# Moving a PSUM copy from VectorE to ScalarE, and bias presets from TensorE to VectorE, in a gated edge-message kernel

## The edit

The copy of the segment sums goes to ScalarE, between gate and the next hidden. VectorE presets the bias of three of four chunks in two halves, one after silu has read its half of PSUM, one after the message. The one-hot waits for the segment sums that read its buffer. GpSimd's node add moves ahead of the body's first sum; the first node load is issued ahead of the loop. In the tail, the square root and reciprocal are taken for two groups of nodes at a time, and warming matmuls before and after the loop are redistributed.

```diff
+PRESETS = 3
...
             load_x(0, 3)
+            load_nodes(0)
...
-                wait(sp, x_added, j - 1)
-                load_nodes(j - 1)
+                if j > 1:
+                    sp.wait_ge(x_added, j - 1)
+                    load_nodes(j - 1)
...
-                pool.wait_ge(sums_added, b * (2 * BODY) + 4)
+                wait(pool, sums_added, b * (2 * BODY))
...
             def add(b, s):
                 c = b * BODY + s
+                if s == 0:
+                    add_nodes(b)
                 at = window_starts(c)
                 pool.wait_ge(sums_staged, c + 1)
                 for h in range(2):
-                    if s == 2 and h == 0:
+                    if s == 0 and h == 0:
                         pool.wait_ge(x_added, b + 1)
...
-                if s == 1:
-                    add_nodes(b)
...
                     second(s, silu_ready, gate_ready)
+                if exists(c - 1):
+                    act.wait_ge(seg_done, c)
+                    wait(act, sums_added, c * 2 - 4)
+                    act.activation(staged[(s - 1) % 2][:, :, :], p_first[(s - 1) % 2][:, :, 0:WINDOW], ACT.Copy)\
+                       .then_inc(sums_staged, 1)
                 if exists(c + 2):
...
-            def preset(biased):
-
-                dve.tensor_copy(p_second[0][:, :, :, :], bias_two[:, :, :].rearrange("p k (o d) -> p k o d", o=1)
-                                .broadcast_to([P, 2, 2 * TILES, D])).then_inc(biased, 1)
+            def preset(s, o, biased):
+
+                dve.tensor_copy(p_second[s % 2][:, o, :, :], bias_two[:, o, :].rearrange("p (k d) -> p k d", k=1)
+                                .broadcast_to([P, 2 * TILES, D])).then_inc(biased, 1)
...
-                if exists(c) and s % 2 == 0:
+                if exists(c):
+                    presets = (s + 2) % BODY < PRESETS and exists(c + 2)
+                    if presets:
+                        dve.wait_ge(silu_ready, c + 1)
+                        preset(s, 0, biased)
                     gated(c, s)
-                if exists(c - 1):
-                    dve.wait_ge(seg_done, c)
-                    wait(dve, sums_added, c * 2 - 4)
-                    dve.tensor_copy(staged[(s - 1) % 2][:, :, :], p_first[(s - 1) % 2][:, :, 0:WINDOW])\
-                       .then_inc(sums_staged, 1)
-                if exists(c) and s % 2 == 1:
-                    gated(c, s)
-                if s % 2 == 0 and exists(c) and exists(c + 2):
-                    preset(biased)
+                    if presets:
+                        preset(s, 1, biased)
...
+                    wait(dve, seg_done, c)
                     hot(s + 1, rel[:, bass.ds(c + 1, 1), :], onehot_ready)
...
-                for o in range(2 if s % 2 else 0):
+                for o in range(2 if s % BODY >= PRESETS else 0):
...
                     sums_of(c, s)
-                    if s % 2 == 0:
-                        pe.wait_ge(biased, j * (BODY // 2) + (s // 2 + 2))
+                    if (s + 2) % BODY < PRESETS:
+                        pe.wait_ge(biased, presets(j, s + 2))
                     pe.wait_ge(gate_ready, c + 1)
                     second(s + 2, second_done)
```

More of the change, by code:

```diff
@@ L32 @@
 assert FINALS * FINAL == BLOCKS and CHUNKS % BODY == 0 and CHUNKS <= HALF
-assert BLOCKS == CHUNKS // BODY
+assert BLOCKS == CHUNKS // BODY and FINALS % 2 == 0 and DIRECT == 2
 def build(nc, x_nodes, x_edges, dst_firsts, dst_tiles, first_weights, second_weights, b_first, b_second, out):
@@ L358, in _ @@
                 if not is_direct(f):
-                    pool.wait_ge(rstd_ready, f + 1)
+                    pool.wait_ge(rstd_ready, f // 2 + 1)
                     pool.wait_ge(y_copied, copies(f))
@@ L413, in _ @@
                            .then_inc(y_copied, 1)
-                if f:
-                    cols = slice((f - 1) * FINAL, f * FINAL)
+                if f and f % 2 == 0:
+                    cols = slice((f - 2) * FINAL, f * FINAL)
                     act.wait_ge(summed, f)
@@ L451, in step @@
                     dve.wait_ge(second_warm, 1)
-                    preset(biased)
+                    for k in range(2):
+                        for o in range(2):
+                            preset(k, o, biased)
                     dve.wait_ge(dst_t_in, 16)
@@ L456, in step @@
                     dve.wait_ge(iota_ready, 1)
-                if exists(c) and s % 2 == 0:
-                    gated(c, s)
-                if exists(c - 1):
-                    dve.wait_ge(seg_done, c)
-                    wait(dve, sums_added, c * 2 - 4)
-                    dve.tensor_copy(staged[(s - 1) % 2][:, :, :], p_first[(s - 1) % 2][:, :, 0:WINDOW])\
-                       .then_inc(sums_staged, 1)
-                if exists(c) and s % 2 == 1:
-                    gated(c, s)
-                if s % 2 == 0 and exists(c) and exists(c + 2):
-                    preset(biased)
+                if exists(c):
[3 more added lines that the diff above has]
+                        preset(s, 0, biased)
+                    gated(c, s)
+                    if presets:
+                        preset(s, 1, biased)
                 if s == 3 and exists(c + 1):
@@ L531, in chunk_work @@
                 dve.wait_ge(w_gate, c + 1)
-                preset(w_biased)
+                for o in range(2):
+                    preset(0, o, w_biased)
                 message(0, w_msg)
@@ L550, in before @@
                 dve.wait_ge(sums_added, HALVES)
-                preset(w_biased)
+                for o in range(2):
+                    preset(0, o, w_biased)
                 dve.sem_inc(w_added, 1)
                 dve.sem_inc(w_target, 1)
-            sweep(dve, chunk_work, [(w_target, 3 + WINDOWS), (w_biased, 1), (w_msg, 1), (w_onehot, WINDOWS),
+            sweep(dve, chunk_work, [(w_target, 3 + WINDOWS), (w_biased, 2), (w_msg, 1), (w_onehot, WINDOWS),
                                     (w_half, WINDOWS), (w_added, WINDOWS)], before,
@@ L563, in variance, with inverse, direct @@
                 dve.tensor_reduce(stat[:, 0, cols], sq[f % 2][:, :, :], AX.X, ALU.add).then_inc(summed, 1)
-            def inverse(f):
-                cols = slice(f * FINAL, (f + 1) * FINAL)
-                dve.wait_ge(std_ready, f + 1)
+            def inverse(n):
+                cols = slice(2 * n * FINAL, (2 * n + 2) * FINAL)
+                dve.wait_ge(std_ready, n + 1)
                 dve.reciprocal(stat[:, 2, cols], stat[:, 1, cols]).then_inc(rstd_ready, 1)
-                if is_direct(f):
-                    dve.wait_ge(rstd_ready, f + 1)
-                    norm(dve, f, folded(f).rearrange("p (b d) -> p b d", d=D), direct_normed)
+            def direct(f):
+                dve.wait_ge(rstd_ready, f // 2 + 1)
+                norm(dve, f, folded(f).rearrange("p (b d) -> p b d", d=D), direct_normed)
             for f in range(FINALS + 1):
@@ L575, in _ @@
                     variance(f)
-                if f:
-                    inverse(f - 1)
+                if f and f % 2 == 0:
+                    inverse(f // 2 - 1)
+                    direct(f - 1)
         @block.tensor
@@ L588, in _ @@
             pe.wait_ge(warm_rows_ready, 1)
-            for o in range(2):
-                warm = pe.matmul(p_second[0][:, o, :, :].rearrange("p t d -> p (t d)"), warm_rows[:, :],
+            for n in range(4):
+                warm = pe.matmul(p_second[n // 2][:, n % 2, :, :].rearrange("p t d -> p (t d)"), warm_rows[:, :],
                                  warm_rows[:, :].rearrange("p (o n) -> p o n", o=1).broadcast_to([P, TILES, P]),
@@ L594, in _ @@
             warm.then_inc(second_warm, 1)
-            keep_warm(6)
+            keep_warm(4)
             pe.wait_ge(w1_in, 16)
@@ L639, in segment, with presets @@
                 last.then_inc(seg_done, 1)
+            def presets(j, s):
+                return j * (2 * PRESETS) + 2 * (s // BODY * PRESETS + s % BODY + 1)
             def begin():
@@ L645, in begin @@
                         if c == 2:
-                            pe.wait_ge(bias_ones_ready, 5)
-                            pe.wait_ge(bias_step, 8)
                             pe.wait_ge(w2_in, 16)
-                            pe.wait_ge(biased, 1)
                         pe.wait_ge(hidden_ready, c - 1)
+                        pe.wait_ge(biased, presets(0, c - 2))
                         second(c - 2, second_done)
@@ L664, in _ @@
             begin()
+            pe.wait_ge(bias_ones_ready, 5)
+            pe.wait_ge(bias_step, 8)
             with pe.Fori(0, CHUNKS // BODY - 1) as j:
@@ L685, in _ @@
                 if s < 2:
-                    if s == 0:
-                        pe.wait_ge(biased, CHUNKS // 2)
+                    if (s + 2) % BODY < PRESETS:
+                        pe.wait_ge(biased, presets(CHUNKS // BODY - 1, s + 2))
                     pe.wait_ge(gate_ready, c + 1)
@@ L694, in chunk_work @@
                 pe.wait_ge(w_hidden, c + 1)
```

(5 more changed lines are left out.)

## The computation

```python
h = silu(e @ W1 + b1);  h = silu(h @ W2 + b2)
g = silu(e @ G1 + g1);  g = sigmoid(g @ G2 + g2)
summed = segment_sum(h * g, dst, num_segments=12500)
out = layernorm(x + (x + summed))
```

## The kernel as it stood

| | before |
|---|---|
| time, median of 3 runs | 980.12 us (980.04 to 980.87) |
| profiled execution: time / span | 980.61 us / 978.5 us |
| PE busy | 962.2 us (98%) |
| DVE busy | 838.8 us (86%) |
| ACT busy | 835.1 us (85%) |
| POOL busy | 369.0 us (38%) |
| chain that ended last | PE 96%, DVE 1%, POOL 1%, issue 1% |
| bias matmuls (L617) | 784, 84.1 us busy, 377 ns each |
| ACT silu waits for PE second layer (L625) | 125.2 us over 392 times |
| granted TensorE clock, 20 to 960 us | 1.00 |

### Profiler output for the unedited kernel

How to read it: one execution, slowest core, us unless ns; L and a number is a source line. 1 busy time by engine, 2 the same in 40 slices (tenths; PEclk the granted TensorE clock), 3 DMA queues, 4 the chain that set the end, 5 groups by cost and what they waited for, 6 DMA issues and landing times.

```text
span 978.5 us, 99765 instructions
## 1 busy us (share of the span) xinstructions
PE 962.2 (98%) x41957; PEld 735.8 (75%) x41958; DVE 838.8 (86%) x1710; ACT 835.1 (85%) x1216; POOL 369.0 (38%) x1017
## 2 busy tenths in 40 slices
PE   7999999999999999999999999999999999999996
PEld 4777777777777777777777777777777777777775
DVE  5788888888888888888888888888888888888885
ACT  4888888888888888888888888888888888888885
POOL 7333333333333333333333333333333333333333
PEclk9999999999999999999999999999999999999998
DMA  4344444444344444444344444444444444444423
GB/s 127 102 113 113 120 115 112 114 116 118 111 113 113 118 116 113 114 115 119 112 113 112 116 118 114 113 114 119 114 113 111 116 117 116 113 113 117 116 60 135
DMA packets 81169, 111.41 MB, mean 114 GB/s; under 512 B 22529, under 2 KB 30977, under 8 KB 81154
## 3 DMA queue, kind: packets, MB, share of 16 engines
q1 hardware_dynamic: 80578, 111.03, 41.0%
q10 hardware_dynamic: 576, 0.16, 0.1%
HBM read 107.95 MB, written 3.21 MB: 114 GB/s over the span
## 4 chain that ended last, share of the span: by engine, by line
PE 96%; DVE 1%; POOL 1%; issue 1%; ACT 0%; POOLq 0%; ACTq 0%
PE p_second L625 38%; PE p_first L606 36%; PE p_first L637 18%; PE p_second L617 4%; DVE stat L563 1%; DVE y L199 0%; POOL sums L286 0%; PE p_first L584 0%; DVE stat L568 0%; PE p_second L721 0%; ACT sq L409 0%; POOL bias_rows L303 0%; POOL bias_ones L280 0%; DVE chunk_outside L515 0%; DVE most_outside L516 0%
## 5 line engine op out<-in xcount | busy, mean ns | idle before, releaser
L336 POOL TENSOR_TENSOR sums<-sums,staged 128x48 f32 x784 | 267.0, 341 | 567.1 <-DVE staged L463 500.2
L625 PE MATMUL p_second<-w2g,hidden 64*64 64x64 f32 x25088 | 452.2, 219 | 4.6 <-issue 2.6
L625 PEld LDWEIGHTS p_second<-w2g,hidden 64*64 64x64 f32 x25088 | 441.5, 135 | 12.5 <-issue 6.3
L374 ACT ACTIVATE hidden<-p_first,b1g 128x1024 f32<-128x1024 f32 x392 | 438.6, 1119 | 4.8 <-PE p_first L606 4.8
L606 PE MATMUL p_first<-x_in,w1g 64*64 64x512 f32 x3136 | 426.7, 601 | 0.4 <-issue 0.3
L637 PEld LDWEIGHTS p_first<-onehot,msg 64*64 64x64 f32 x12544 | 262.7, 134 | 212.4 <-issue 204.9
L378 ACT ACTIVATE silu<-p_second 128x512 f32<-128x512 f32 x392 | 234.1, 597 | 125.2 <-PE p_second L625 125.2
L431 DVE SCALAR_TENSOR_TENSOR msg<-gate,silu 128x512 f32<-128x512 f32 x392 | 271.2, 692 | 77.5 <-ACT gate L379 65.9
L637 PE MATMUL p_first<-onehot,msg 64*64 64x48 f32 x12544 | 260.8, 217 | 1.2 <-issue 1.0
L424 DVE TENSOR_TENSOR onehot<-iota,rel 128x384 f32<-128x384 f32 x392 | 248.3, 633 | 14.5
L436 DVE COPY p_second<-bias_two 128x1024 f32<-128x1024 f32 x196 | 238.5, 1217 | 0.0
(11 more groups left out here) (56 smaller groups left out, 87.3 us busy)
## 6 DMA issues: line engine op xcount, KB each, us to landing
x_in<-x_edges SPq DMA_DIRECT2D x392, 256.0 KB, 2.7
x_t<-x_nodes SPq DMA_DIRECT2D x98, 32.0 KB, 2.5
out<-y SPq DMA_DIRECT2D x14, 224.0 KB, 2.6
dst_t<-dst_tiles SPq DMA_DIRECT2D x98, 16.0 KB, 2.1
dst_first<-dst_firsts SPq DMA_DIRECT2D x2, 98.0 KB, 3.3
w1g<-w_first ACTq DMA_DIRECT2D x1, 64.0 KB, 3.3
bias_two<-b_second ACTq DMA_DIRECT2D x1, 64.0 KB, 4.0
w2g<-w_second ACTq DMA_DIRECT2D x1, 32.0 KB, 3.6
```

Source lines behind the costliest of these rows:

```text
L336: pool.tensor_tensor(sums[:, bass.ds(at[h], WINDOW)], sums[:, bass.ds(at[h], WINDOW)], staged[s % 2][:, h, :], ALU.add).then_inc(sums_adde ...
L374: act.activation(hidden[s % 2][:, :, :], p_first[s % 2][:, :, :], ACT.Silu, bias=b1g1[:, 0:1])\
L625: last = pe.matmul(p_second[s % 2][D * h:D * h + D, o, t, :], hidden[s % 2][rows, h, edges], w2g2[rows, :], start=False, stop=True, skip_g ...
```

## Timing with the edit

The edit cost 8.1% of the run time.

The changed kernel takes 1059.24 us (median of 4 runs, 1057.38 to 1060.09) beside 980.5 us for the kernel before on the same chip: a ratio of 1.0807, 95% interval 1.0788 to 1.0826. It is 8% slower.

The account below looks back on a forecast made before the run. TensorE was taken to bound the edge loop: 0.25 us less per body, some 24 us in 98 bodies, gives about 956 us; with about half eaten, 14 us saved, 966 us, 8 times in 10 between 955 and 981.

Parts of the forecast that it names:

- scaling, node add and the two sums would be done about 2.1 us after the block lands: GpSimd, body start: node load lands at 482.6, its work ends near 484.7, when ScalarE wants the staging buffer.
- the strongest way to a slower kernel: Late node load delays third chunk's copy, hidden and TensorE 0.4 us per body; about 994 us; chance of slower 0.15.
- the forecast's body: One pass over four chunks in the edge loop, shortened by about 0.25 us if nothing else becomes the bound.
- the way back to TensorE: Late node load delays ScalarE's third-chunk copy, so hidden and then TensorE, by 0.4 us in each body.
- Fewer bias matmuls: TensorE's second layer: dropping bias matmuls in one more chunk per body saves about 0.25 us.
- 24 had been the ceiling: Edge loop: some 24 us saved in 98 bodies if nothing else becomes the bound, about 956 us.
- The two other fears: VectorE near 95% busy with three presets in a row; ScalarE's copy path about 2.25 us, as long as TensorE's step.
- VectorE's 95%: VectorE, 86% busy before, loses four 254 ns copies, gains a 1217 ns preset per body: near 95%.

## Afterwards

### Why the prediction was wrong

The forecast was 966 us, faster; the kernel took 1059.2 us, slower by 8%.

**The main cause: the node add was moved ahead of the body's first sum, while its load is still issued too late for that.** A body's node block is loaded behind four loads of edges in one queue, and the last of these is issued only when the first layer of the body's last chunk has freed its buffer. GpSimd therefore sat waiting for the DMA for 2.9 us per body, with the first chunk's sums behind the node add; those held a staging buffer, ScalarE's copy of the third chunk waited for it, and TensorE's next first layer waited for the copy. That first layer leads back to the next node load, so the delay recurs in every body: 0.79 us to the issue, 2.49 to the start of scaling, 3.24 for GpSimd's four operations, 0.43 to the first layer, 3.49 to the last first layer make 10.44 us per body. With the node add alone put back the kernel took 944.0 us, and with the load alone issued two chunks earlier 942.4 us. Either removes the loss and leaves a body of about 9.23 us (segment starts at 505.82 and 515.05 us in the run with the node add put back).

**The step that failed: that scaling, node add and the two sums would be done about 2.1 us after the block lands, just in time for the copy.** The path through the late load and the copy had been seen, and even named as the strongest way to a slower kernel, at 994 us; it was not followed round to the next load. With 2.1 us for GpSimd and the other links as measured the loop sums to 9.30 us, just inside the 9.33 of the forecast's body (9.58 less 0.25); it left no room for a longer term. In the changed kernel the four operations took 3.24 us, gaps included. The scaling took 599 ns on average instead of 398, the node add 845 instead of 467, a sum 426 instead of 341. In the body read scaling and the first sum ran beside VectorE's message, which reads two operands from SBUF, and the node add beside its one-hot, which does so too. With the message taking one operand from PSUM (and so leaving silu out of the product), scaling took 395 ns, the node add 449, a sum 281, and the kernel 975.4 us: 84 of the 115 us between 1059 and 944 hang on this meeting. Even then the four operations took 2.35 us and not 2.1, since 0.17 to 0.50 us pass between one and the next. In the kernel before, the move of the node add alone cost only 1% (989.9 us against 979.5): there the same four operations took 2.47 us and the loop 9.68 against the body's 9.58 without the move. So the move and the new order of VectorE's work cost far more together than the move by itself.

The Trainium skill, SBUF — State Buffer, "Who interferes with whom", says that a VectorE instruction with two SBUF inputs and a GpSimd instruction that reads SBUF exclude one another, and that the one that starts first keeps the port. The traces agree: a node add that started 0.01 us behind the one-hot took 0.86 us, one that started 0.13 us ahead of it took 0.45 while the one-hot took 0.74 instead of 0.55.

**A second slip was the way back to TensorE.** The delay was thought to reach TensorE through hidden, ScalarE's next operation behind the copy, at 0.4 us in each body. It reaches it sooner: the next first layer overwrites the PSUM that the copy reads, so it waits for the copy itself (0.80 us idle in the body read, 77.3 us in all). The stall per body, 10.44 - 9.23 = 1.2 us, was three times the 0.4 us of the prediction's slow case.

**What held.** Fewer bias matmuls were worth what was said, and a little more. With the node add put back the kernel is 36 us faster than before, where 24 had been the ceiling; 34 of them are the body's 9.58 - 9.23 = 0.35 us in 98 bodies. The step that lost its bias matmuls fell from 2.55 to 2.26 us, 0.29 where 0.25 had been counted; the step that keeps them went from 2.48 to 2.46. The two other fears did not come true. With the node add put back ScalarE is 94% and VectorE 90% busy, and TensorE still ends the chain with 95% of it. VectorE's 95% had been a slip in the sum: one preset of 1217 ns more and four copies of 254 less are 0.20 us per body, which makes 90% of 956 us. Nor did presets bound the slow kernel: with two presets instead of three VectorE was busy 98 us less, TensorE 29 us more, and the time fell by 8 us only.

How the 115 us divide can be told from the same loop. Without the meeting of GpSimd and the message, GpSimd's four operations took 2.35 instead of 3.24 us; 0.89 us in 98 bodies are 87 us, near the 84 that came back. With 2.35 us and the other links as in the changed kernel the loop is an estimated 9.55 us (9.58 measured over eight bodies), still 0.32 more than the 9.23 that TensorE needs; in 98 bodies that is the rest of 31 us. All 115 us come back without the wait for the load, meeting or not: GpSimd's node add still took 809 ns on average with the load issued earlier, and the kernel 942.4 us. So the late load is the condition, and the meeting sets most of its size. What stays open is how the 84 us divide between the message and the one-hot, since taking away the meeting with the message also moved the node add ahead of the one-hot.

### What to carry to other kernels

When work is moved earlier in a loop, follow its inputs: find the instruction that issues its load, and close the loop from that issue through the moved work back to what allows the next issue; if the sum of its links exceeds the body, it is the new bound, however idle the engine looks. When a reorder decides which operations of another engine they run beside, price an idle engine's operations by that, and not at their mean: in the trace before a sum took 0.28 us alone and 0.49 beside a message, while the scaling took 0.40 us at most between 100 and 900 us, so that its length beside a message was open. A small edit in a rewrite should be tried alone in both directions: here it cost 1% in the old kernel and 12% in the new one.

### What the runs showed of the hardware

GpSimd's add of 128x48 took 0.27 to 0.28 us beside nothing or beside a VectorE copy into PSUM, and 0.72 us when it began 0.10 us into a VectorE message with two SBUF inputs. Reading one operand of that message from PSUM instead left its length as it was (679 against 685 ns) and took the meeting away. ScalarE's copy of 128x96 out of PSUM took 251 ns, as VectorE's 254. A preset of 128x1024 took VectorE 1217 ns in one instruction; each half took 691, so splitting it adds up to 0.17 us of span, part of which overlaps the neighbouring instruction.
